# A float32 graph kernel: the last chunk's second branch in unsplit float32 matmuls, its residual through an identity matmul, and one norm of four tiles

**Profile.** How to read it: one execution, slowest core, us unless ns; L and a number is a source line. 1 busy time by engine, 2 the same in 40 slices (tenths; PEclk the granted TensorE clock), 3 DMA queues, 4 the chain that set the end, 5 groups by cost and what they waited for, 6 DMA issues and landing times.

```text
span 420.8 us, 5224 instructions
## 1 busy us (share of the span) xinstructions
PE 410.4 (98%) x1807; PEld 337.3 (80%) x1807; DVE 262.2 (62%) x419; ACT 203.1 (48%) x244; POOL 13.5 (3%) x23
## 2 busy tenths in 40 slices
PE   6999999999999999999999999999999999999994
PEld 3788888888888888888888888888888888888884
DVE  2998666548663686628666296645866368564265
ACT  3886454346543563445444464435644455443032
POOL 3103000000000000000000000000000000000000
PEclk9699999999999999999999999999999999999996
DMA  6998854418643385434844266441964248540000
GB/s 215 364 398 337 289 197 137 162 52 285 197 159 131 109 289 180 153 109 170 293 143 150 100 222 252 150 150 61 312 199 150 100 134 309 165 158 8 2 26 25
DMA packets 22441, 74.06 MB, mean 176 GB/s; under 512 B 2656, under 2 KB 2912, under 8 KB 22432
## 3 DMA queue, kind: packets, MB, share of 16 engines
q1 hardware_dynamic: 21744, 72.10, 49.8%
q0 software_dynamic: 688, 1.84, 1.4%
HBM read 71.83 MB, written 2.10 MB: 176 GB/s over the span
## 4 chain that ended last, share of the span: by engine, by line
PE 96%; DMA 2%; DVE 1%; SPq 0%; ACT 0%; issue 0%; DVEq 0%
PE acc L292 28%; PE acc L293 28%; PE acc L296 28%; PE mlp L308 3%; PE mlp L309 2%; PE mlp L312 2%; DMA x_in<-x 2%; PE merged L309 1%; PE merged L308 1%; PE merged L312 1%; PE turned L335 1%; DVE normed L626 0%; SPq L217 0%; DVE x_lo L543 0%; PE acc L324 0%; ACT x_hi L448 0%
## 5 line engine op out<-in xcount | busy, mean ns | idle before, releaser
L292 PE MATMUL acc<-a_hi,x_hi 128*128 128x512 f32 x512 | 202.0, 395 | 3.3 <-DVE x_lo L543 3.0
L293 PE MATMUL acc<-a_hi,x_lo 128*128 128x512 f32 x512 | 200.7, 392 | 0.0
L296 PE MATMUL acc<-a_lo,x_hi 128*128 128x512 f32 x512 | 200.5, 392 | 0.0
L557 DVE TENSOR_TENSOR a_lo<-a_in,a_hi 128x1024 fp32r<-128x1024 f32 x124 | 151.4, 1232 | 53.0 <-ACT a_hi L461 51.6
L461 ACT CAST a_hi<-a_in 128x1024 fp32r<-128x1024 f32 x124 | 127.8, 1046 | 29.6 <-DMA a_in<-adj_t 28.1
L292 PEld LDWEIGHTS acc<-a_hi,x_hi 128*128 128x128 f32 x512 | 96.9, 189 | 25.2 <-DVE x_lo L543 4.3
L296 PEld LDWEIGHTS acc<-a_lo,x_hi 128*128 128x128 f32 x512 | 96.8, 189 | 21.3 <-DVE a_lo L553 0.6
L293 PEld LDWEIGHTS acc<-a_hi,x_lo 128*128 128x128 f32 x512 | 97.0, 189 | 20.2
L477 ACT ACTIVATE h<-mlp,bias_sb 128x512 f32<-128x512 f32 x45 | 30.9, 687 | 91.6 <-PE mlp L312 91.6
L562 DVE CAST h_hi<-h 128x512 fp32r<-128x512 f32 x60 | 25.6, 427 | 68.0 <-ACT h L477 57.9
L566 DVE TENSOR_TENSOR h_lo<-h,h_hi 128x512 fp32r<-128x512 f32 x60 | 41.5, 692 | 2.0
(11 more groups left out here) (110 smaller groups left out, 160.5 us busy)
## 6 DMA issues: line engine op xcount, KB each, us to landing
a_in<-adj_t SPq DMA_DIRECT2D x124, 512.0 KB, 4.0
x_sb<-x SPq DMA_DIRECT2D x8, 256.0 KB, 5.7
a_in<-adj_t SPq DMA_DIRECT2D x8, 256.0 KB, 7.4
x_in<-x SPq DMA_DIRECT2D x8, 256.0 KB, 6.3
out<-normed POOLq DMA_DIRECT2D x7, 256.0 KB, 3.9
w_in<-wts SPq DMA_DIRECT2D x1, 512.0 KB, 6.9
out<-normed SPq DMA_DIRECT2D x2, 128.0 KB, 1.8
bias_sb<-bias POOLq DMA_DIRECT2D x1, 3.0 KB, 3.9
```

The source lines that it names most:

```text
L292: nc.tensor.matmul(acc[b][:, :], xh, ah, start=(t == 0), stop=False)
L293: nc.tensor.matmul(acc[b][:, :], xl, ah, start=False, stop=False)
L296: last = nc.tensor.matmul(acc[b][:, :], xh, al, start=False, stop=(t == T - 1))
L557: nc.vector.tensor_tensor(a_lo[:, s, :], a_in[:, g % LOADS, :], a_hi[:, s, :].bitcast(F32), ALU.subtract).then_inc(a_lo_ready, 1)
```

**Old kernel.**

- measured, median of 3: 419.38 us
- the profiled execution's span: 420.8 us
- TensorE (PE) busy: 410.4 us, 98%
- VectorE (DVE) busy: 262.2 us, 62%
- ScalarE (ACT) busy: 203.1 us, 48%
- the chain that ended last: PE 96%, DMA 2%, DVE 1%

**Computes.**

```python
def _layernorm(x, axis=-1, eps=1e-05):
    m = jnp.mean(x, axis=axis, keepdims=True)
    v = jnp.var(x, axis=axis, keepdims=True)
    return (x - m) / jnp.sqrt(v + eps)
# x, x2: 4096 x 128, adj: 4096 x 4096, W1, W2: 3 x 128 x 128, Wm: 128 x 256, all float32
def _cxin_conv(x, a, eps, W, b):
    ax = a @ x
    h = ax + (1.0 + eps[0]) * ax
    for i in range(3):
        h = jax.nn.relu(h @ W[i].T + b[i])
    return h
out1 = _cxin_conv(x, adj, eps1, W1, b1)
out2 = _cxin_conv(x2, adj, eps2, W2, b2)
result = _layernorm(x + jnp.concatenate((out1, out2), axis=1) @ Wm.T + bm)
```

**Patch.** Branch 2 of the last chunk keeps its halves, but each layer of a half is one matmul of the float32 values as they are (`w_in`, `h`), not three of their parts. ScalarE evicts the first half and VectorE the second, each with bias and relu in the same instruction. The merge of that chunk is one unsplit matmul of 128 columns for each tile and branch. GpSimd makes x + bm of that chunk early on, split into two parts, and two matmuls with an identity put it into the row banks. The norm reads the row banks in PSUM, and one square root, one reciprocal and one set of refining steps serve all four tiles. The matmuls of one row by ones and their data are gone. The other chunks keep their split products, transposes and norm.

```diff
-        mlp2_half = [[mlp[1], spare], [turned, acc[0]], [acc[1], spare2]]
-        rows_half = [merged, mlp[0]]
+        layer_half = [[mlp[1], spare], [spare2, acc[0]], [mlp[1], spare]]
+        rows_half = [merged, turned]
...
-            nc.gpsimd.memset(ones[:, :].bitcast(F32), 1.0).then_inc(ones_ready, 1)
-            pool.wait_ge(small_loaded, 64)
-            nc.gpsimd.tensor_copy(row_hi[:, :], row_in[:, :]).then_inc(row_hi_ready, 1)
-            pool.wait_ge(row_hi_ready, 1)
-            nc.gpsimd.tensor_tensor(row_lo[:, :], row_in[:, :], row_hi[:, :].bitcast(F32),
-                                    ALU.subtract).then_inc(row_lo_ready, 1)
+            pool.wait_ge(ident_ready, 1)
+            nc.gpsimd.tensor_copy(ident_r[:, :], ident[:, :]).then_inc(ident_r_ready, 1)
...
+            pool.wait_ge(small_loaded, 64)
+            pool.wait_ge(x_lo_ready, 2 * XPIECES)
+            for j in range(TILES):
+                cols = slice(j * D, (j + 1) * D)
+                nc.gpsimd.tensor_tensor(resid[:, cols], x1_sb[:, LAST * COLS + j * D:LAST * COLS + (j + 1) * D],
+                                        bm_rows[:, :], ALU.add).then_inc(resid_ready, 1)
+            pool.wait_ge(resid_ready, TILES)
+            nc.gpsimd.tensor_copy(resid_hi[:, :], resid[:, :]).then_inc(resid_hi_ready, 1)
+            pool.wait_ge(resid_hi_ready, 1)
+            nc.gpsimd.tensor_tensor(resid_lo[:, :], resid[:, :], resid_hi[:, :].bitcast(F32),
+                                    ALU.subtract).then_inc(resid_lo_ready, 1)
...
+            def rows_residual(half):
+                cols = columns(half)
+                nc.tensor.matmul(rows_half[half][:, cols], ident_r[:, :], resid_hi[:, cols], start=True, stop=False)
+                nc.tensor.matmul(rows_half[half][:, cols], ident_r[:, :], resid_lo[:, cols], start=False, stop=False)
+            def half_layer(l, half):
+                cols = columns(half)
+                pe.wait_ge(half_ready[half], l + 1)
+                nc.tensor.matmul(layer_half[l][half][:, cols], w_in[:, LAYERS + l, :], h[:, 1, cols],
+                                 start=True, stop=True).then_inc(layer_half_done[half], 1)
+            def rows_of(b, j):
+                half = j // (TILES // 2)
+                last = b == 1 and j == tiles_of(half).stop - 1
+                if b == 0:
+                    pe.wait_ge(h_ready[0], count(LAST, STAGES, LAYERS))
+                else:
+                    pe.wait_ge(half_ready[half], LAYERS + 1)
+                done = nc.tensor.matmul(rows_half[half][:, j * P:(j + 1) * P], h[:, b, j * P:(j + 1) * P],
+                                        w_in[:, 2 * LAYERS + b, :], start=False, stop=last)
+                if last:
+                    done.then_inc(rows_half_done[half], 1)
...
+            pe.wait_ge(resid_lo_ready, 1)
+            pe.wait_ge(ident_r_ready, 1)
             with pe.Fori(1, LAST) as c:
                 chunk(c, c - 1, LAGS)
             chunk(LAST, LAST - 1, LAST_LAGS, early_layers)
-            for l in range(2):
-                for half in range(2):
-                    bias_first(l, half)
+            pe.wait_ge(y_ready, LAST)
             for half in range(2):
-                layer(1, LAST, 0, half)
+                rows_residual(half)
             for half in range(2):
-                bias_first(2, half)
-            rows_bias(0)
-            pe.wait_ge(h_ready[0], count(LAST, STAGES, LAYERS, None))
-            rows_bias(1)
-            for half in range(2):
-                layer(1, LAST, 1, half)
-            rows_branch1(0, 0)
-            for half in range(2):
-                layer(1, LAST, 2, half)
-            rows_branch1(0, 1)
-            rows_branch2_high(0)
-            rows_branch2_low(0)
-            rows_branch1(1, 2)
-            rows_branch2_high(1)
-            rows_branch1(1, 3)
-            rows_branch2_low(1)
+                half_layer(0, half)
+            rows_of(0, 0)
+            half_layer(1, 0)
+            rows_of(0, 1)
+            half_layer(1, 1)
+            rows_of(0, 2)
+            half_layer(2, 0)
+            rows_of(0, 3)
+            half_layer(2, 1)
+            for j in range(TILES):
+                rows_of(1, j)
...
+            def take_acc_half(half):
+                cols = columns(half)
+                act.wait_ge(group_used, CHUNKS * GROUPS)
+                nc.scalar.activation(h[:, 1, cols], acc[1][:, cols], ACT.Copy,
+                                     scale=gain[:, 1:2]).then_inc(half_ready[half], 1)
+            def take_layer_half(l):
+                cols = columns(0)
+                act.wait_ge(layer_half_done[0], l + 1)
+                nc.scalar.activation(h[:, 1, cols], layer_half[l][0][:, cols], ACT.Relu,
+                                     bias=bias_sb[:, LAYERS + l:LAYERS + l + 1]).then_inc(half_ready[0], 1)
...
-            for b, n, half in TAIL:
-                if (b, n) == (0, 2):
-                    deviation(LAST - 1)
-                if n == 0:
-                    take_acc(b, LAST)
-                else:
-                    take_layer(b, LAST, n - 1, half)
+            take_acc(0, LAST)
+            take_layer(0, LAST, 0)
+            deviation(LAST - 1)
+            take_layer(0, LAST, 1)
             for half in range(2):
-                deviation(LAST, half)
+                take_acc_half(half)
+            for l in range(LAYERS):
+                take_layer_half(l)
+            deviation(LAST)
...
+            def take_last_layer():
+                dve.wait_ge(layer_done[0], CHUNKS * LAYERS)
+                nc.vector.tensor_scalar(h[:, 0, :], mlp[0][:, :], bias_sb[:, LAYERS - 1:LAYERS], 0.0,
+                                        ALU.add, ALU.max).then_inc(h_ready[0], 1)
+            def take_layer_half(l):
+                cols = columns(1)
+                dve.wait_ge(layer_half_done[1], l + 1)
+                nc.vector.tensor_scalar(h[:, 1, cols], layer_half[l][1][:, cols],
+                                        bias_sb[:, LAYERS + l:LAYERS + l + 1], 0.0,
+                                        ALU.add, ALU.max).then_inc(half_ready[1], 1)
+            def rows_moments(half):
+                dve.wait_ge(rows_half_done[half], 1)
+                for j in range(TILES)[tiles_of(half)]:
+                    statistics(j, rows_half[half])
+                dve.wait_ge(stats_ready, LAST * TILES + tiles_of(half).stop)
+                for j in range(TILES)[tiles_of(half)]:
+                    variance(j)
...
-            for b, n, half in TAIL:
-                if (b, n) == (0, 1):
-                    norm_step(LAST - 1, 0)
-                    norm_step(LAST - 1, 1)
-                if (b, n) == (0, 2):
-                    norm_step(LAST - 1, 2)
-                if (b, n) == (1, 0):
-                    low_half(0, 0)
-                    low_half(0, 1)
-                elif (b, n) == (0, 3):
-                    high_h(0, LAST, n)
-                elif half is None:
-                    split_h(b, LAST, n)
-                else:
-                    low_half(n, half)
-                if (b, n, half) == (1, 1, 1):
-                    low_h(0, LAST, 3)
-            first, second = (range(TILES)[tiles_of(half)] for half in range(2))
-            residual(LAST, 0)
-            dve.wait_ge(y_ready, LAST + 1)
-            for j in first:
-                statistics(j)
-            dve.wait_ge(stats_ready, LAST * TILES + first.stop)
-            for j in first:
-                variance(j)
-            residual(LAST, 1)
-            dve.wait_ge(y_ready, LAST + 2)
-            for j in second:
-                statistics(j)
-            invert(LAST, 0)
-            dve.wait_ge(stats_ready, LAST * TILES + second.stop)
-            for j in second:
-                variance(j)
-            refine(LAST, 0, 0)
-            refine(LAST, 1, 0)
-            invert(LAST, 1)
-            refine(LAST, 2, 0)
-            for k, j in enumerate(first):
-                refine(LAST, k, 1)
-                normalise(LAST, j, 0)
-            refine(LAST, 2, 1)
-            for j in second:
-                normalise(LAST, j, 1)
+            split_h(0, LAST, 0)
+            norm_step(LAST - 1, 0)
+            norm_step(LAST - 1, 1)
+            split_h(0, LAST, 1)
+            norm_step(LAST - 1, 2)
+            split_h(0, LAST, 2)
+            take_last_layer()
+            for l in range(LAYERS):
+                take_layer_half(l)
+            for half in range(2):
+                rows_moments(half)
+            invert(LAST)
+            for k in range(3):
+                refine(LAST, k)
+            for half in range(2):
+                for j in range(TILES)[tiles_of(half)]:
+                    normalise(LAST, j, rows_half[half])
```

More of the change, by code:

```diff
@@ L47 @@
 NW = 2 * LAYERS + 2
-ROW = LAYERS * D + HALF
 STAGES = LAYERS + 1
@@ L57 @@
 WARM = 8
-TAIL = ([(0, 0, None), (0, 1, None), (0, 2, None), (1, 0, None), (0, 3, None)]
```

(125 more changed lines are left out.)

**Estimate beforehand.** TensorE's split matmuls bound the kernel until 406.3 us; in the end, 9.0 us of TensorE becomes 5.4 to 6.9 us, less up to 1.7 us for the clock. Taking 2.2 us off the median gave 417.2 us, range 415.3 to 419.3.

**After the run.** Faster: a run takes 1.0% less time than it did.

The changed kernel took 415.38 us, the median of 4 runs (414.93 to 415.89), against 419.43 us for the kernel before (418.96 to 419.82): 4.05 us less, a ratio of 0.9899 with a 95% interval of 0.9865 to 0.9933, that is 2.8 to 5.7 us. The profiled execution after has a span of 414.2 us and a launch time of 415.89 us, 0.5 us above its median. A launch is 1.6 to 1.8 us longer than its span wherever both are on record, so the profiled execution before, with a span of 420.8 us, was a launch of some 422.5 us, not a little but about 3 us above its median. Its mean granted clock was 0.982, and 0.997 after. So the difference of the two spans, 6.6 us, is more than the change is worth.

What follows compares the result with a forecast made beforehand.

Steps and rivals of the forecast that it cites:

- The unsplit price: Last chunk's end: each of fourteen unsplit matmuls takes 0.35 to 0.46 us, giving 5.4 to 6.9 us against 9.0 us.
- the waits: Last chunk's end: hops between layers, some 0.4 us of eviction, mostly hidden behind the other half and branch 1 tiles.
- The step that failed: Before the last chunk's end, until 406.3 us: TensorE's split matmuls of the big product, left alone by the change.
- The step on the clock: Last chunk's end: old half clock for 3.5 us cost about 1.7 us; a fall in the new stretch about evenly likely.
- its own sum: Last chunk's end: TensorE's shorter work saves 3.6 to 2.1 us at full clock.
- The norm: Norm and store after TensorE's last work: length kept, left at 5.5 us.

**Why the prediction was too small in its gain.**

**The main cause.** TensorE's work in the last chunk's end became shorter at one and the same clock; with the clock's own share that is 2.2 to 2.7 of the 4.05 us. With the granted clock at 1.00 in both, the old end took 13.6 us from the last 512-column matmul to the end of the program, in three executions, and the new one 11.4 us, in two: 2.2 us, all of it TensorE's. Its part went from 8.2 us (403.67 to 411.83 us in an execution of the kernel before) to 5.8 us (402.75 to 408.57 us), while norm and store stayed at 5.5 and 5.6 us. The first and the last matmul of the old end in that execution (timeline):

```profile
403.67 0.40 PE L312 MATMUL mlp<-h_lo,w_hi 128*128 128x512 f32 x1
...
411.33 0.50 PE L355 MATMUL mlp<-w_hi,h_lo 128*128 128x128 f32 x3
```

With the fourteen one-row bias matmuls left out of the kernel before, its end took 12.5 us and TensorE's part 7.0 us (403.32 to 410.3), in one profile. So about half of the 2.2 us is those matmuls, and the other half, 1.1 us, is the remaining split work against the unsplit form with its identity matmuls. That second half is not shorter matmuls. From start to start the split steps that remain are 6 x 0.35 + 8 x 0.33 = 4.7 us, and the unsplit ones with the identity 4.8 us (prices in the next paragraph). The rest of TensorE's part, apart from the 512-column matmul at its front and the last one's modelled end, is waits: by the distances between starts an estimated 1.8 us with the split form alone and 0.5 us in the changed kernel. It fits that a hop from one layer to the next was two evictions, 0.38 us of ScalarE and 0.42 us of VectorE, and is now one of 0.47 us.

**The unsplit price was right for the layers and too high for the row tiles.** The prediction took 0.35 to 0.46 us for each of fourteen unsplit matmuls and 5.4 to 6.9 us for the stretch. Six of 256 columns took 0.43 us, eight of 128 columns 0.22 us, four identity matmuls 0.12 us: 6 x 0.43 + 8 x 0.22 + 4 x 0.12 = 4.8 us, below the sum. With some 0.5 us of waits and 0.3 us until the last matmul's modelled end it is 5.6 us, inside it. The two errors cancel, and that is luck: the short ones are cheaper than assumed, and the waits, which the prediction called mostly hidden, are not. The unsplit form is not cheaper everywhere. A layer half costs 0.43 us where three split steps cost 0.35. A row tile costs 0.22 us where three split steps cost 0.33: split steps of 128 columns, each with its own weight load, started 0.11 us apart (ten starts from 410.33 to 411.33 us in the execution above), hardly sooner than those of 256 columns, 0.12 us.

The Trainium skill, "FP8 and Floating Point Precision", section "TensorE Precision Notes", says that true FP32 takes four passes through the array. The trace roughly agrees: a split matmul of 512 columns took 0.23 us from start to start, 0.114 us for 256 columns, and the unsplit 0.43 us are 3.8 times that.

**The step that failed is the one that put the gain ahead of the last chunk's end at nothing.** The prediction held that the change leaves alone all that comes before that end. It took 2.2 us off for the end, and the end gave that: 2.2 us at one clock, 2.7 us on the mean of the profiles. The rest of the measured 4.05 us (2.8 to 5.7) arose earlier. Five profiles have the old end with its one-row matmuls (four of the kernel before, one with a load moved at its start); their mean span is 418.6 us. Two have the new end as it is (the changed kernel, and the same with a load swapped at its start), with a mean span of 414.5 us. Of these 4.1 us, 2.7 lie in the end and 1.4 ahead of it. The size of that second part is loose: the interval of the times leaves it 0.1 to 3.5 us.

It arises in the first 20 us. From the start of the 31st matmul of the big product to that of its last one it is 385.8 us in all eleven profiles; the 31st started at 16.7 to 19.7 us in the five with the old end, and at 15.4 to 16.9 us in four with the new end (the two above, and two with fourteen matmuls added to the end). TensorE waits there for the first pieces of x2. The longest such wait was 0.4 to 4.7 us in the five and 1.2 to 1.8 us in the four, and the granted clock was at half for a time between 9 and 17 us in three of the five and in one of the four. In the first profiles of the two kernels, the wait (timeline) and the stretch (windows), before and after:

```profile
11.20 0.79 PE L292 MATMUL acc<-a_hi,x_hi 128*128 128x512 f32 x1 [2.95 <-DVE x_lo L543]
10.00:17.00 7.00, 5.80 (x14) 4.55 (x15) 6.58 (x9) 5.90 (x10) 2.46 (x2) 0.51 1.00 378
...
8.95 0.50 PE L277 MATMUL acc<-a_hi,x_hi 128*128 128x512 f32 x1 [1.16 <-DVE x_lo L500]
10.00:17.00 7.00, 6.14 (x25) 4.14 (x24) 4.76 (x7) 4.69 (x8) 0.00 (x0) 1.00 1.04 397
```

The change does touch this stretch: a small load is another one, and GpSimd no longer splits a row there. What in it moves the start stays open. With the small load of the kernel before put into the changed one, the time stayed at 415.36 us, though the one profile had the later start (16.9 us); with it taken out of the kernel before's start the ratio was 0.9988 (0.9949 to 1.0026). So that load is not shown to be the reason, nor excluded.

**The step on the clock missed as well,** in two ways that nearly cancel, which makes the 2.2 us for the end luck too. The prediction read the 9.0 us of TensorE, part of them at half clock, as the old end's usual state. Of five executions with the old end, the clock fell in two, which took 14.8 to 14.9 us, and stayed up in three, which took 13.6 to 13.7 us; the fall costs 1.2 us, not 1.7. The mean of the five is 14.1 us; less 11.4 us that is the 2.7 us, of which 0.5 is the clock. Against this, the prediction held it about evenly likely that the clock would fall in the new end as well, and so took 2.2 us where its own sum allowed 2.1 to 3.6. In the four profiles of the new end the clock stayed at 1.00 until TensorE's work was done.

**What lowers the clock in the old end stays open.** One-row matmuls were suspected. But the clock stayed up in three executions that had them, and in the changed kernel with fourteen of them added. With the old bias matmuls on 128 rows, or without them, it stayed up too, but in one profile each, and one profile cannot tell a cure from the three in five that need none.

**The norm was right.** It was expected to keep its length and did: the addition of the residual is gone from VectorE, but the four tiles are normalised in 1.37 us (410.55 to 411.92), out of PSUM, with no overlap between the halves.

**What to carry to other kernels.**

Where narrow products run alone, with nothing behind which to hide the splits, count what one product costs in TensorE steps and in hops: three split steps of 128 columns cost more than one unsplit float32 matmul (0.33 against 0.22 us), at 256 columns it was the other way round (0.35 against 0.43), and the unsplit form needs one eviction for a hop where the split one needed two. A one-row bias matmul is not free filling: fourteen of them added to the changed kernel made its end 2.4 us longer, and left out of the kernel before they made its end 1.1 us shorter, as waits took a part of their place. When a change also touches the first loads, do not put the time ahead of the stretch that it aims at down as fixed; here some 1.4 us of the gain arose in the first 20 us. Before a halved clock in one profile is priced as a cost of the kernel, look at several executions; here it was there in two of the five that had the old end.

**What the runs showed of the hardware.**

At a change between matmuls of one row and of 128 rows the weight load was not hidden. In an execution of the kernel before, the load for the first layer starts only as its matmul does, 0.20 us after the last one-row matmul started (timeline):

```profile
404.93 0.27 PE L324 MATMUL acc<-ones,row_lo 1*128 1x256 f32 x1
405.13 0.19 PEld L308 LDWEIGHTS mlp<-h_hi,w_hi 128*128 128x128 f32 x1
405.13 0.39 PE L308 MATMUL mlp<-h_hi,w_hi 128*128 128x256 f32 x1
...
405.36 0.28 PE L309 MATMUL mlp<-h_hi,w_lo 128*128 128x256 f32 x1
```

That matmul then takes 0.23 us to the next start. With all fourteen bias matmuls of the kernel before on 128 rows, the load ran under the matmul ahead and both distances were 0.11 to 0.12 us: about 0.2 us for a border, four borders in the end, and an end of 12.9 us against 13.6. Fourteen matmuls added to the changed kernel showed the same: with one row its end took 13.8 us and with 128 rows 12.9 us, 0.9 us over four borders, 0.8 of it in TensorE's part, at a clock of 1.00.
